# A fused attention and feed-forward kernel: key and query operands staged one chunk earlier in three buffers, and the softmax shift carried as six more contraction rows

## The diff under test

The pipeline is one step deeper: in the step of chunk i the scores for the maxima and the values are those of chunk i+2, and the projections, stores and loads of operands those of chunk i+3. `kbd`, `qst` and `cT` have three buffers; `kbd` and `qst` have 102 rows in place of 96. The six new rows of `kbd` hold constants (one for the keys of their own sequence, zero for the others), set once; the six new rows of `qst` get the turned, negated maxima by one DMA a chunk, issued on ScalarE's queue (96 rows of 512 bytes, 49,152 bytes in all, in runs of 64 bf16 numbers). The `pick` matmul is gone, and each second score is one matmul with a contraction of 102 rows. The negated maxima are cut into parts in the next step (slot 0) and turned in its slot 1. The normalized result z of layer 0 goes to DRAM chunk by chunk and is loaded from there as `cT` in layer 1; the copy on GpSimd is gone. The two computations of the gate are spread over slots 2 to 5 of steps 11 and 18, and all hardware loops are unrolled.

```diff
+SHIFT = 2 * PARTS
+ALL_ROWS = ROWS + SHIFT
+RING = 3
...
+
+        prob_all = sb("prob", [128, 4, 8, S])
+        prob = [prob_all[:, j] for j in range(4)]
+        w_nat = prob_all[:].rearrange("p j h t -> p (j h t)")[:, 0:NW * D].rearrange("p (n f) -> p n f", n=NW)
+        zT = [sb(f"zT{k}", [128, TOK]) for k in range(2)]
         vbd = [sb(f"vbd{k}", [128, NP, H, 2 * VW]) for k in range(2)]
         wT = sb("wT", [128, NW, D])
...
+        cT = [sb(f"cT{k}", [128, TOK]) for k in range(RING)]
         qpart = [sb(f"qpart{k}", [128, PARTS, TOK], bf16) for k in range(2)]
...
-
-        pick_of = sb("pick_of", [2 * PARTS * GP, 2, GP])
-        pick = sb("pick", [2 * PARTS * GP, GP, 2 * S], bf16)
+        own_b = sb("own_b", [128, 2])
...
+        UNITS = {3: (0, 1), 5: (2, 3), 7: (4, 5), 9: (6, 7)}
+        UNITS_OF_GATES = {5: (0, 1), 6: (2, 3), 8: (4, 5), 9: (6, 7)}
+        MAX_T = 1
+        GATES = {11: 0, 18: 1}
+        GATED = (10, 16)
...
+            def __init__(self, g):
+                def chunk(n):
+                    return Chunk(n) if 0 <= n < 2 * NC else None
+                self.g = g
+                self.att, self.mxc, self.val, self.prep = chunk(g), chunk(g + 2), chunk(g + 2), chunk(g + 3)
+                self.turned = chunk(g + 1)
+                self.ahead, self.far, self.done = chunk(g + 4), chunk(g + 5), chunk(g - 1)
+                self.layer = self.att.layer
+                self.gate = GATES.get(g)
+                self.units = UNITS if self.gate is None else UNITS_OF_GATES
+
...
+            def load_cT(c):
+
+                sp.wait_ge(d_z[c.c % 2], c.c // 2 * 16 + 16)
+                sp.wait_ge(v_ps, c.n - 2)
+                sp.dma_start(cT[c.r][:], zd[c.c]).then_inc(d_cT[c.r], 16)
+
+            def store_z(c):
+                sp.wait_ge(zT_ok, c.c + 1)
+                sp.dma_start(zd[c.c], zT[c.k][:]).then_inc(d_z[c.k], 16)
...
             def get(c):
 
-                freed, q_stored, k_stored = held((c.n - 1) * 8, c.u * 32 + 32, c.u * 48 + 48)
-                if after(freed):
-                    sp.wait_ge(s2_ps, freed)
+                if after(c.n - 2):
+                    sp.wait_ge(s2_ps, (c.n - 2) * 8)
 
                 def get_q():
-                    sp.wait_ge(d_qput[c.k], q_stored)
-                    sp.dma_start(qst[c.k][:].rearrange("r h p t -> r h (p t)"),
-                                 qpd[c.k].rearrange("h d s (b t) -> (d s b) h t", b=2)).then_inc(d_qget[c.k], 16)
+                    sp.wait_ge(d_qput[c.k], c.u * 32 + 32)
+                    sp.dma_start(qst[c.r][0:ROWS].rearrange("r h p t -> r h (p t)"),
+                                 qpd[c.k].rearrange("h d s (b t) -> (d s b) h t", b=2)).then_inc(d_qget[c.r], 16)
...
+            for s in STEPS:
+                if of(s.ahead, 0):
+                    load_ctx(s.ahead)
+                if of(s.ahead, 1):
+                    load_cT(s.ahead)
+                if of(s.far, 0):
+                    load_x(s.far)
+                if s.prep is not None:
+                    put(s.prep)
+                if of(s.done, 0):
+                    store_z(s.done)
+                if s.prep is not None:
+                    get(s.prep)
+                if of(s.done, 1):
+                    store(s.done)
+            store(LAST)
...
+            def shift_rows(b, lows):
+
+                pool.wait_ge(c_own, 1)
+                pool.wait_ge(ln_rs, 3)
+                pool.wait_ge(q_lo, lows)
+                nc.gpsimd.tensor_copy(
+                    kbd[0][ROWS:ALL_ROWS, :, S * b:S * b + S, :].rearrange("r h t p -> r h (t p)"),
+                    own_b[ROWS:ALL_ROWS, b:b + 1].rearrange("r (h o) -> r h o", o=1).broadcast_to(
+                        [SHIFT, H, S * NP])).then_inc(c_ones, 1)
+                pool.wait_ge(c_ones, b + 1)
...
-            def fetch(c):
-
-                pool.wait_ge(v_ps, c.n)
-                pool.wait_ge(zT_ok, c.c + 1)
-                nc.gpsimd.tensor_copy(cT[:], zT[:, bass.ds(c.c * TOK, TOK)]).then_inc(f_ok, 1)
...
             def maxT(c):
                 act.wait_ge(mT_pe, c.n + 1)
-                if after((c.n - 1) * 8):
-                    act.wait_ge(s2_ps, (c.n - 1) * 8)
+                if after(c.u):
+                    act.wait_ge(d_shift[c.k], c.u * 16)
                 nc.scalar.copy(mxT[c.k][:], mT_ps[0:96]).then_inc(mT_ok, 1)
 
...
+            def shift_in(c):
+
+                act.wait_ge(mT_ok, c.n + 1)
+                if after(c.n - 2):
+                    act.wait_ge(s2_ps, (c.n - 2) * 8)
+                nc.scalar.dma_start(qst[c.r][ROWS:ALL_ROWS].rearrange("r (e j) p q -> r e (j p) q", e=4),
+                                    mxT[c.k][:].rearrange("r g (e q) -> r (g e) q", e=2)).then_inc(d_shift[c.k], 16)
+
...
                 p, half = n // 2, n % 2
                 if n == 0:
-                    pe.wait_ge(mT_ok, c.n + 1)
+                    pe.wait_ge(d_shift[c.k], c.u * 16 + 16)
                 if after(c.n * 8 + (n - 1)):
                     pe.wait_ge(exp_ok, c.n * 8 + (n - 1))
-                for g in range(UNIT_H // 2):
-
-                    nc.tensor.matmul(s2[n % 2][:, 2 * S * g:2 * S * g + 2 * S], pick[:, NP * g + p, :], mxT[c.k][:, half, :],
-                                     start=True, stop=False)
-                    for j in range(2 * g, 2 * g + 2):
-                        h = UNIT_H * half + j
-                        last = nc.tensor.matmul(s2[n % 2][:, S * j:S * j + S], kbd[c.k][:, h, :, p], qst[c.k][:, h, p, :],
-                                                start=False, stop=j % 2 == 1)
+                for j in range(UNIT_H):
+                    h = UNIT_H * half + j
+                    last = nc.tensor.matmul(s2[n % 2][:, S * j:S * j + S], kbd[c.r][:, h, :, p], qst[c.r][:, h, p, :],
+                                            start=True, stop=True)
                 last.then_inc(s2_ps, 1)
 
...
+            pe.wait_ge(c_set, 5)
+            pe.wait_ge(d_w3, 48)
+            turn_weights(range(3))
+            pe.wait_ge(w_done, 3)
+            for j in range(3):
+                c = Chunk(j)
+                turn_ctx(c)
+                turn_x(c)
+                cross_keys(c)
+                cross_queries(c)
+                if j < 2:
+                    values(c, c)
+
+            pe.wait_ge(q_r, 3)
...
+            maxT(Chunk(0))
+            for u in range(8):
+                scores(Chunk(1), u)
+            pe.wait_ge(c_av, 2)
+            pe.wait_ge(c_ones, 2)
+            pe.wait_ge(d_ones, 16 * (RING - 1))
...
+                    if s.gate is not None:
+                        if n == 2:
+                            gate_hidden(s.gate, s.mxc)
+                        if n == 4:
+                            gate_logits(s.gate)
+                        if n == 5:
+                            gate_turned(s.gate)
+                            gate_over(s.gate)
+                    if s.mxc is not None:
+                        for unit in s.units.get(n, ()):
+                            scores(s.mxc, unit)
+                    if n == 7 and of(s.done, 0):
+                        turn_z(s.done, s.prep)
+                    if n == 4 and of(s.val, 1):
+                        value_ranks(s.val, s.prep)
+                    if n >= 2 and n % 2 == 0:
+                        times_values(s.att, n - 2)
```

More of the change, by code:

```diff
@@ L32, with __init__ @@
 class Chunk:
[L35 to L40, removed]
+    def __init__(self, n):
+        self.layer = n // NC
+        self.c = n % NC
+        self.n = n
+        self.k = n % 2
+        self.u = n // 2
+        self.r = n % RING
+        self.w = n // RING
 def after(value):
-    return not isinstance(value, int) or value > 0
+    return value > 0
 def xattn_ffn_kernel(nc, x, ctx_in, wq, wk, wv, gw1, gb1, gw2, gb2,
@@ L168, in xattn_ffn_kernel @@
         d_qput, d_kput = sem2("d_qput"), sem2("d_kput")
-        d_qget, d_kget = sem2("d_qget"), sem2("d_kget")
+        d_qget = [sem(f"d_qget{k}") for k in range(RING)]
+        d_kget = [sem(f"d_kget{k}") for k in range(RING)]
+        d_cT = [sem(f"d_cT{k}") for k in range(RING)]
+        d_z, d_shift = sem2("d_z"), sem2("d_shift")
         d_out = sem2("d_out")
@@ L195, in xattn_ffn_kernel @@
         block = st.enter_context(nc.Block())
[L198 to L236, removed]
@@ L238, in _, with of @@
+        def of(c, layer):
+            return c is not None and c.layer == layer
+        STEPS = [Step(g) for g in range(2 * NC)]
+        LAST = Chunk(2 * NC - 1)
         @block.sync
@@ L334, in get @@
                     get_k()
[L336 to L369, removed]
@@ new lines, in store @@
+            def store(c):
+                sp.wait_ge(o_ok, c.c + 1)
+                sp.dma_start(o_d[:, c.c * NP:c.c * NP + NP, :], osb[c.k][:]).then_inc(d_out[c.k], 16)
+            load(Chunk(0))
+            for n in range(3):
+                weight(n, d_w3)
+            load(Chunk(1))
+            for n in range(3, NW):
```

(190 more changed lines are left out.)

564 lines of the change are left out of this document (196 added, 368 removed).

## The computation

```python
# layer 0
q = relu(layernorm(x) @ Wq.T); k = relu(ctx @ Wk.T); v = relu(ctx @ Wv.T)
x = x + softmax(8 ** -0.5 * q_h @ k_h.T) @ v_h          # per head h
# layer 1
hs = layernorm(x)
pooled = hs.mean(axis=1)
h = relu(pooled @ gw1.T + gb1)
top_vals, top_idx = top_k(h @ gw2.T + gb2, 2)
gates = softmax(top_vals)
def svd_moe(x, Wm, U, S, V, b):                          # for q, k, v and o
    xv = einsum('bsd,bkrd->bksr', x, V[top_idx]) * S[top_idx]
    return x @ Wm.T + einsum('bksr,bkor,bk->bso', xv, U[top_idx], gates) + b
q, k, v = svd_moe(hs, q...) * 8 ** -0.5, svd_moe(hs, k...), svd_moe(hs, v...)
x = x + svd_moe(softmax(q_h @ k_h.T) @ v_h, o...)
```

## The kernel as it stood

| what | value |
|---|---|
| median of 3 runs | 738.2 us (735.18 to 738.75) |
| profiled execution | 742.08 us, its span 740.4 us |
| busy: TensorE matmul, weight load | 665.2 us (90%), 495.2 us (67%) |
| busy: VectorE, ScalarE, GpSimd | 474.0 us (64%), 362.8 us (49%), 182.2 us (25%) |
| the two score passes of TensorE, `pick` matmuls | 141.0 us and 139.4 us, 138.9 us |
| bytes moved by DMA | 115.24 MB in 176029 packets, 156 GB/s over the span |
| mean granted clock of TensorE | 0.959 |

### Profiler output for the unedited kernel

The page is one execution under the profiler, slowest core; times in us unless marked ns, Lnnn a source line. Parts: engine busy times, 40 slices in busy tenths (PEclk is TensorE's granted clock), DMA queues, the critical chain, the costliest instruction groups (busy, mean ns, idle before and its releaser), DMA issues. The chain is left out here.

```text
span 740.4 us, 26883 instructions
## 1 busy us (share of the span) xinstructions
PE 665.2 (90%) x10778; PEld 495.2 (67%) x10778; DVE 474.0 (64%) x1254; ACT 362.8 (49%) x726; POOL 182.2 (25%) x274
## 2 busy tenths in 40 slices
PE   4598899999999986988869999999999999999996
PEld 2377677777777765655637666776777677767774
DVE  5467677777777877457547656765675566556652
ACT  5367677778767774433423342334333433343341
POOL 5223343334333442222102120212021202120100
PEclk9679999999999999899979999999999999999996
DMA  5987888888878866246517345744574447445700
GB/s 120 284 204 209 202 205 209 214 217 216 208 200 209 210 172 172 90 84 172 147 27 185 122 128 125 184 122 130 116 184 133 132 103 184 137 133 102 186 17 29
DMA packets 176029, 115.24 MB, mean 156 GB/s; under 512 B 10434, under 2 KB 167778, under 8 KB 175970
## 3 DMA queue, kind: packets, MB, share of 16 engines
q1 hardware_dynamic: 175970, 114.40, 61.2%
HBM read 59.86 MB, written 54.53 MB: 154 GB/s over the span
## 5 line engine op out<-in xcount | busy, mean ns | idle before, releaser
L602 ACT ACTIVATE prob<-ps_s 128x512 f32<-128x512 f32 x256 | 147.1, 595 | 109.8 <-PE ps_s L1015 109.7
L716 DVE TENSOR_REDUCE mx<-ps_s 128x8 f32<-128x512 f32 x256 | 164.7, 686 | 42.2 <-PE ps_s L991 41.1
L991 PE MATMUL ps_s<-kbd,qst 96*64 96x128 bf16 x2048 | 141.0, 293 | 12.8 <-DMA qst<-q_parts_dram 10.8
L1011 PE MATMUL ps_s<-mxT,pick 96*128 96x128 bf16 x1024 | 138.9, 223 | 4.3 <-DVE sg_o L865 2.4
L1015 PEld LDWEIGHTS ps_s<-qst,kbd 96*128 96x128 bf16 x2048 | 132.3, 114 | 10.8 <-issue 10.0
L1015 PE MATMUL ps_s<-qst,kbd 96*128 96x64 bf16 x2048 | 139.4, 197 | 0.0
L991 PEld LDWEIGHTS ps_s<-kbd,qst 96*64 96x64 bf16 x2048 | 104.0, 124 | 34.2 <-issue 15.7
L1011 PEld LDWEIGHTS ps_s<-mxT,pick 96*128 96x128 bf16 x1024 | 106.2, 104 | 17.3 <-issue 11.5
L1029 PEld LDWEIGHTS ps_av<-prob,vbd 128*18 128x18 f32 x4096 | 60.9, 98 | 43.2 <-issue 36.3
L1029 PE MATMUL ps_av<-prob,vbd 128*18 128x64 f32 x4096 | 85.3, 222 | 2.6 <-ACT prob L602 2.4
L408 POOL TENSOR_TENSOR qpart<-q_rest,qpart 128x512 bf16<-128x512 f32 x32 | 37.2, 1162 | 186.7 <-ACT qpart L531 186.7
(11 more groups left out here) (127 smaller groups left out, 1011.7 us busy)
## 6 DMA issues: line engine op xcount, KB each, us to landing
kbd<-k_parts_dram SPq DMA_DIRECT2D x64, 384.0 KB, 6.7
qst<-q_parts_dram SPq DMA_DIRECT2D x32, 768.0 KB, 7.3
q_parts_dram<-qpart SPq DMA_DIRECT2D x32, 512.0 KB, 3.2
k_parts_dram<-kpart SPq DMA_DIRECT2D x32, 384.0 KB, 2.9
k_parts_dram<-kpart SPq DMA_DIRECT2D x32, 256.0 KB, 3.1
q_parts_dram<-qpart SPq DMA_DIRECT2D x32, 256.0 KB, 3.5
x<-in_x_dram SPq DMA_DIRECT2D x16, 256.0 KB, 6.2
ctx_sb<-in_ctx_dram SPq DMA_DIRECT2D x16, 256.0 KB, 7.9
```

Of the source, the lines that this page charges most:

```text
L602: nc.scalar.activation(prob[n % 4][:].rearrange("p h t -> p (h t)"), s2[n % 2][:], ACT.Exp).then_inc(exp_ok, 1)
L716: nc.vector.tensor_reduce(mx[:, 2 * g:2 * g + 2, :].rearrange("q b (g p) -> q g b p", p=NP)[:, :, :, p], s1[unit % 2][:].rearrange("q (g b ...
L991: last = nc.tensor.matmul(s1[unit % 2][S * a:S * a + S, 128 * j:128 * j + 128], qst[c.k][0:ROWS, h, p, :], kbd[c.k][0:ROWS, h, :, p], star ...
L1011: nc.tensor.matmul(s2[n % 2][:, 2 * S * g:2 * S * g + 2 * S], pick[:, NP * g + p, :], mxT[c.k][:, half, :], start=True, stop=False)
```

## Forecast, written ahead of the run

The prediction took TensorE to bound the kernel, with DMA close behind in layer 0. From 738 us it took 28 (layer 1), 5 (layer 0) and 8 (gates), and added 6 (prologue): 703 us, range 684 to 727.

## On the chip

The edit cost 8.1% of the run time.

The changed kernel takes 798.47 us (median, 795.94 to 799.7) against 738.12 us before: the ratio is 1.0812, with a 95% interval of 1.078 to 1.0843. It is 8% slower, where 703 us was forecast. Its profiled execution has a span of 795.6 us, against 740.4 us.

The account below looks back on a forecast made before the run.

Parts of the forecast that it names:

- What TensorE saves by the matmuls taken out: All steps: removing 32 pick matmuls a step takes 1.9 us a step off TensorE, or 1.3 us if weight loads bind.
- In layer 1 nothing else is near its limit: Layer 1: only TensorE is near its limit, so 16 steps give back 21 to 31 us, taken as 28.
- DMA leaves hardly 0.4 us a step in layer 0: Layer 0: with the added transfers DMA needs 16.6 of about 17 us a step, so the layer gains only 5 us.
- saturation as the strongest way to a slower kernel: Layer 0: new transfers saturate DMA, steps grow by 2 us, 32 us in all, time about 747 us; chance of slower 0.07.
- 1 us of DMA a step for the maxima in 384 short runs: Layer 0: the maxima's DMA, 384 short runs at about 41 ns of one engine each, adds about 1 us a step.
- A third chunk in the prologue costs some 6 us: Prologue, before the first step: preparing a third chunk adds some 6 us of latencies.
- The gates: 8 us: The two gates' steps: spreading their work over slots mostly removes TensorE's waits of 5.2 + 2.1 + 1.4 us, saving 8 us.

## Review

### Why the prediction was wrong

The main cause of the 8% is order, not work: in three places something that waits, or takes long, was put ahead of something that TensorE needs, in a queue that is served in order. Each order was changed alone, with all bytes and matmuls kept. With x of the next chunks (and one context) loaded before the first stores the kernel took 778.9 us in place of 798.5; with the store of z behind the operand loads 770.8 us; with the maxima of layer 1 in slots 3 to 6 again 778.1 us. The three together took 734.0 us against 738.1 us before the change, so they account for the whole loss. With a fourth order changed as well, the cutting of the maxima behind the gated ranks, the kernel took 720.7 us, which is 17.7 us above the 703 us forecast.

The step that failed in the prediction is its sum of busy times: the waits in these queues stood in it at nothing. They were 36.6 us for VectorE's gated ranks in layer 1 and 32.6 us for the load of the queries (`qst`) in layer 0, and the fill grew by 32.3 us where 6 us were counted.

**What TensorE saves by the matmuls taken out: right.** The prediction read 1.3 to 1.9 us a step from the rate of the groups (one `pick` matmul and two scores in 0.12 us). A step computes its shifted scores in four blocks; the 16 matmuls of a block take 0.53 us, against eight groups of 0.12 us, so it is 1.7 us a step. It shows in the time once nothing stands in front of it: with the three orders changed and the cutting of the maxima put behind the gated ranks too, a step of layer 1 took 22.9 us against 24.5 us, and the kernel 720.7 us. The Trainium skill, on the page "TensorE: Matmul & The Clock Gate", section "Weight-path perf modes — Fast Weight Load (FWL) and DoubleRow", states that the fast weight load is on for 128 weight columns of a type that isn't FP32. The trace fits this, with a new matmul and its load of 128 bf16 columns each 33 ns, though it does not show the mode itself. The formula of the section "LDWEIGHTS (loading the stationary operand)" of the Trainium skill's same page gives 107 ns as an estimate for one such load. The records of these loads last 110 to 152 ns and overlap, so for what a matmul costs in a row of them the 33 ns count.

**"In layer 1 nothing else is near its limit", so the saved 28 us come back in full: wrong.** VectorE's busy time of 76 of 120 us was read as slack, and the sum had no term for waiting on it. But the change moved two pieces of its work to the end of a step and the start of the next: the last maxima into slot 9, and their cutting into slot 0, ahead of the gated ranks that TensorE's next projections read. TensorE waited 36.6 us for them in layer 1 (5.5 us before), and its step went from 24.5 to 25.4 us. With the maxima early again the wait in a steady step fell from 2.2 to 1.2 us, with their cutting behind the ranks too to 0.2 us, and the step took 22.9 us. A busy share says nothing on which instruction stands at the head of the queue when the consumer comes.

**"DMA leaves hardly 0.4 us a step in layer 0", so 5 us come back there: wrong.** The prediction added up busy time of DMA, took a share of 0.85 as almost full, and named saturation as the strongest way to a slower kernel (747 us). It had no term for when the loads start. Layer 0 did get slower, from 17.7 to 19.4 us a step, because the store of z waits for a copy late in the step, and the loads of the next operands stood behind it in the queue. With the same bytes in the other order the step took 17.4 us, and 225 GB/s were moved where 203 had been. The share was a mean: ahead of the loads of one step DMA stood at a share of 0.11 for 3 us, and during them it was full, at 236 GB/s. Leaving the store of z out (layer 1 then reads x), beside the three edits, gained nothing (737.8 against 734.0 us). The other term in this sum, 1 us of DMA a step for the maxima in 384 short runs, was mis-sized: all of ScalarE's queue, which issues them, took 0.2 us a step in some 100 packets.

**"A third chunk in the prologue costs some 6 us": mis-sized.** It cost 32.3 us. Of these, 18.7 us are VectorE waiting in line for x of chunks 2 and 3, which was loaded only behind the stores of the chunks before; the kernel before had one such wait, of 8.1 us, and the change made it two, of 12.6 and 12.5 us. With the loads early 13.6 us were left. Up to ScalarE's copy of the first turned maxima it was 5.7 us of them, about what the prediction gave for the third chunk. The other 7.9 us lie between that copy and the first exponential, where TensorE waits for the operands of chunk 1 and computes its scores for the maxima: a second pass that the change put ahead of the first step, and that the sum left out.

**"The gates: 8 us": mis-sized.** The waits in view were 5.2 + 2.1 + 1.4 = 8.7 us before and 5.0 us after, so 3.7 us went. What is left of these three is all wait for the gate's weights: spread over slots, the chain on VectorE still ended after TensorE had come to need it. The step with the second gate was 10.2 us longer than its neighbours before, 6.7 us in the changed kernel and 8.2 us with the three orders changed.

**What was missed about the third buffer.** The operands of a chunk are still loaded after slot 6 of one step and used from slot 3 of the next. The load of chunk g+3 waits for the shifted scores of chunk g, in step g, and the maxima's scores of chunk g+3 come in step g+1. The deeper pipeline gave room between the maxima and the shifted scores, and none to the loads that bind in layer 0. With the three orders changed the trace puts other waits ahead of that one: over 60 to 280 us SyncE's queue stood 65.1 us for GpSimd's last part of the keys before it could store, 27.3 us for the stored parts to land before it could load, and 4.8 us for the shifted scores.

What stays open is how much of the 12.9 us for which TensorE still waits for `qst` over 60 to 280 us with the three orders changed (up to 4.5 us at once; 7.4 us before the change) could be had back by an earlier start of the loads, and how much only by fewer bytes, as DMA is full while TensorE waits.

### What to carry to other kernels

When a change moves work between steps, write down for each queue that is served in order what will stand ahead of the instruction that the bottleneck waits for, and when each of those can start; a DMA issue that waits for a late result belongs behind the loads that do not. An engine with a third of its time free can still be the one that is waited for. A mean busy share of DMA says as little: it can be made of idle stretches and full ones, and the loads then start late and run at full load. A loss of 8% came here from three orders and not from added bytes or matmuls, and the gain of the matmuls taken out stayed hidden until they were changed.

### What the runs showed of the hardware

A short wait of TensorE cost more than itself, because the granted clock fell with it. In the changed kernel, layer 0, after 2.78 us of idle time the same 32 matmuls by the values take 1.06 us where they took 0.64 us just before the wait:

```profile
193.19 0.64 PE L1053 MATMUL ps_av<-prob,vbd 128*18 128x64 f32 x32
196.61 1.10 PE L1019 MATMUL ps_s<-kbd,qst 96*64 96x128 bf16 x16 [2.78 <-DMA qst<-q_parts_dram]
...
198.62 1.06 PE L1053 MATMUL ps_av<-prob,vbd 128*18 128x64 f32 x32
```

The windows of the wait and of what follows it show the granted clock, 1.00 (the 2.4 GHz level) up to the end of the wait, with TensorE busy for 1.03 of 3.80 us, and 0.57 behind it (most of the stretch at the 1.2 GHz level):

```profile
192.80:196.60 3.80, 1.03 (x47) 0.81 (x43) 2.52 (x12) 2.36 (x5) 2.77 (x5) 1.00 1.21 242
196.60:199.60 3.00, 2.99 (x64) 2.52 (x64) 1.29 (x2) 1.10 (x2) 0.12 (x1) 0.57 0.76 248
```

Over 110 to 200 us the granted clock was 0.85 in the changed kernel, 1.00 before the change and 0.98 with the three orders changed, while TensorE's busy time was 72.60, 84.89 and 75.50 us. And issuing the one DMA of the maxima, 48 KB written in runs of 64 bf16 numbers, held ScalarE's queue for 0.74 us (median over 32 of them).
